# First half of the inputs loaded into an empty buffer, first weights ahead of it, first block computed chunk by chunk

**Profiler page.** One profiled execution on the slowest core, in us unless ns is written; L12 is line 12 of the kernel. 1 busy time (PEld: TensorE's weight loads), 2 busy tenths in 40 slices (PEclk: granted clock), 3 DMA queues, 4 the chain that ended last, 5 costly groups with the idle time before them and its releaser, 6 DMA issues. The chain is left out here.

```text
span 3121.4 us, 38348 instructions
## 1 busy us (share of the span) xinstructions
PE 2970.8 (95%) x14480; PEld 2500.8 (80%) x14480; DVE 1666.8 (53%) x2032; ACT 1198.3 (38%) x1498; POOL 289.0 (9%) x329
## 2 busy tenths in 40 slices
PE   5999999999999999999999999899999998998696
PEld 4888888888888888888788788799899887776475
DVE  3337344342335535333256556757576526999874
ACT  2325322532224432442122222344454425666553
POOL 4000000000000000001100000022332200000000
PEclk9999999999999999999999999999999999999898
DMA  4222334354332234445724224246545457655200
GB/s 138 95 94 97 101 129 150 130 196 141 113 101 96 96 103 147 142 162 168 187 55 109 55 55 121 76 117 159 155 129 152 143 203 235 221 190 179 78 24 11
DMA packets 254498, 394.13 MB, mean 126 GB/s; under 512 B 19248, under 2 KB 183376, under 8 KB 254240
## 3 DMA queue, kind: packets, MB, share of 16 engines
q1 hardware_dynamic: 221088, 286.83, 30.0%
q0 software_dynamic: 30928, 105.30, 10.1%
q10 hardware_dynamic: 2352, 0.17, 0.2%
HBM read 306.25 MB, written 86.00 MB: 126 GB/s over the span
## 5 line engine op out<-in xcount | busy, mean ns | idle before, releaser
L162 DVE TENSOR_TENSOR ws<-raw,ws 128x1024 fp32r<-128x1024 f32 x272 | 322.4, 1222 | 752.0 <-ACT ws L157 751.8
L157 ACT CAST ws<-raw 128x1024 fp32r<-128x1024 f32 x272 | 273.9, 1052 | 829.5 <-PE acc L392 769.8
L390 PE MATMUL acc<-x,ws 128*128 128x512 f32 x1152 | 449.7, 390 | 32.4 <-DVE ws L162 32.4
L392 PE MATMUL acc<-x,ws 128*128 128x512 f32 x1152 | 448.7, 389 | 0.0
L391 PE MATMUL acc<-x,ws 128*128 128x512 f32 x1152 | 448.6, 389 | 0.0
L390 PE MATMUL acc<-h,ws 128*128 128x512 f32 x1024 | 399.2, 390 | 0.0
L392 PE MATMUL acc<-h,ws 128*128 128x512 f32 x1024 | 398.4, 389 | 0.0
L391 PE MATMUL acc<-h,ws 128*128 128x512 f32 x1024 | 398.3, 389 | 0.0
L390 PEld LDWEIGHTS acc<-x,ws 128*128 128x128 f32 x1152 | 216.6, 188 | 77.9 <-issue 32.8
L391 PEld LDWEIGHTS acc<-x,ws 128*128 128x128 f32 x1152 | 216.6, 188 | 45.4 <-issue 0.5
L392 PEld LDWEIGHTS acc<-x,ws 128*128 128x128 f32 x1152 | 216.5, 188 | 45.1
(11 more groups left out here) (188 smaller groups left out, 5054.2 us busy)
## 6 DMA issues: line engine op xcount, KB each, us to landing
raw<-in_w_units SPq DMA_DIRECT2D x272, 512.0 KB, 3.8
h<-s_scr SPq DMA_DIRECT2D x256, 256.0 KB, 5.1
s_scr<-tmp POOLq DMA_DIRECT2D x128, 256.0 KB, 4.0
h<-a_scr SPq DMA_DIRECT2D x64, 512.0 KB, 6.4
raw<-in_late_units SPq DMA_DIRECT2D x51, 512.0 KB, 4.7
a_scr<-raw POOLq DMA_DIRECT2D x48, 512.0 KB, 4.9
ri_scr<-stage POOLq DMA_DIRECT2D x32, 512.0 KB, 6.2
ri<-ri_scr POOLq DMA_DIRECT2D x16, 1024.0 KB, 7.6
```

The lines of the kernel that those rows point to most:

```text
L157: nc.scalar.copy(dst[0], m.raw[:, k, :]).then_inc(s.hi_done, 1)
L162: nc.vector.tensor_tensor(dst[1], m.raw[:, k, :], dst[0].bitcast(F32), ALU.subtract).then_inc(s.lo_done, 1)
L390: nc.tensor.matmul(out, stationary[0], moving[0], start=start, stop=False)
L392: return nc.tensor.matmul(out, stationary[1], moving[0], start=False, stop=stop)
```

**Timings so far.**

| what | value |
|---|---|
| median of 3 executions | 3135.2 us (3129.78 to 3137.33) |
| the profiled execution: its time, its span | 3123.41 us, 3121.4 us |
| TensorE matmuls busy | 2970.8 us, 95% of the span |
| VectorE, ScalarE busy | 53%, 38% |
| idle before the first matmul | 32.4 us |

**Reference program.**

```python
B, IN, HID, D, N = (4096, 2048, 2048, 512, 4)   # the batch here is 1024
def enc(W1, b1, g, be, W2, b2):
    h = gelu(_ln(x @ W1.T + b1, g, be), approximate=False)
    return (h @ W2.T + b2).reshape(Bsz, N, D)
sr = enc(er_W1, er_b1, er_g1, er_be1, er_W2, er_b2)
si = enc(ei_W1, ei_b1, ei_g1, ei_be1, ei_W2, ei_b2)
...
```

**Change tried.** The eight input units of the first half are loaded straight into `pre`, each with a semaphore of its own and no wait. The queue's order becomes: weight unit 0, inputs 0 and 1, weight unit 1, inputs 2 to 7, then the weights of the second block. ScalarE and VectorE cut in the order of `FIRST_CUTS`. In the first block TensorE waits for each input unit before that unit's two chunks (six matmuls), instead of for all. ScalarE's and VectorE's wait for the constants moves behind the first cuts.

```diff
+    for b in range(2):
+        for k in range(2):
+            if b:
+                sp.wait_ge(s.lo_done, FIRST_CUTS.index(("w", k)) + 1)
+            sp.dma_start(m.raw[:, k, :], io.w_units[2 * b + k]).then_inc(s.raw_loaded[k], 16)
+            for n in range(0 if k == 0 else 2, 2 if k == 0 else X_UNITS):
+                if b == 0:
+                    sp.dma_start(first_x(m, n), io.x_units[n]).then_inc(s.x_loaded[n], 16)
...
-    for q in range(4):
-        pair(q, io.x_units, 2 * q)
...
+FIRST_CUTS = [("w", 0)] + [("x", n) for n in range(4)] + [("w", 1)] + [("x", n) for n in range(4, X_UNITS)]
+def first_x(m, n):
+    return m.pre[:, bass.ts(n, UNIT)]
...
 def encoder_scalar(nc, act, io, m, s):
+    for kind, n in FIRST_CUTS:
+        if kind == "w":
+            cut_hi(nc, act, m, s, X_UNITS // 2, w_slot(m, 0, n), n)
+        else:
+            act.wait_ge(s.x_loaded[n], 16)
+            nc.scalar.copy(x_slot(m, n)[0], first_x(m, n)).then_inc(s.hi_done, 1)
+    act.wait_ge(s.consts_loaded, 32)
...
 def encoder_vector(nc, dve, io, m, s):
+    for at, (kind, n) in enumerate(FIRST_CUTS):
+        dst = w_slot(m, 0, n) if kind == "w" else x_slot(m, n)
+        dve.wait_ge(s.hi_done, at + 1)
+        nc.vector.tensor_tensor(dst[1], m.raw[:, n, :] if kind == "w" else first_x(m, n), dst[0].bitcast(F32),
+                                ALU.subtract).then_inc(s.lo_done, 1)
+    dve.wait_ge(s.consts_loaded, 32)
...
             def unit(b, phase, with_x, k):
-                pe.wait_ge(s.lo_done, q * 2 + (k + 1))
+                first = half == 0 and job == JOBS[0] and isinstance(b, int) and b == 0
+                pe.wait_ge(s.lo_done, FIRST_CUTS.index(("w", k)) + 1 if first else q * 2 + (k + 1))
                 for c in range(UC):
+                    if first and c % 2 == 0:
+                        pe.wait_ge(s.lo_done, FIRST_CUTS.index(("x", (UC * k + c) // 2)) + 1)
```

More of the change, by code:

```diff
@@ L129, in pair @@
         for k in range(2):
-            if not isinstance(q, int) or q >= 1:
-                sp.wait_ge(s.lo_done, q * 2 + (k - 1))
+            sp.wait_ge(s.lo_done, q * 2 + (k - 1))
             sp.dma_start(m.raw[:, k, :], src[first + k]).then_inc(s.raw_loaded[k], 16)
-    for q in range(4):
-        pair(q, io.x_units, 2 * q)
+    for b in range(2):
[6 more added lines that the diff above has]
+                    sp.dma_start(first_x(m, n), io.x_units[n]).then_inc(s.x_loaded[n], 16)
     for half in range(HALVES):
@@ L141, in encoder_loads @@
             if job != "W2i":
-                with sp.Fori(0, BLOCKS[job]) as b:
+                with sp.Fori(2 if half == 0 and job == JOBS[0] else 0, BLOCKS[job]) as b:
                     load(b, 0)
@@ L155, in cut_hi @@
 def cut_hi(nc, act, m, s, uses, dst, k):
-    act.wait_ge(s.raw_loaded[k], (uses + 1) * 16)
+    act.wait_ge(s.raw_loaded[k], (uses - (X_UNITS // 2 - 1)) * 16)
     nc.scalar.copy(dst[0], m.raw[:, k, :]).then_inc(s.hi_done, 1)
@@ L2065, in name_semaphores @@
     s.x_sum = one("x_sum")
+    s.x_loaded = [one("x_loaded" + str(n)) for n in range(X_UNITS)]
     s.y_done = one("y_done")
@@ L2181, in _ @@
             act.dma_start(m.table[:, :], io.mean_of_hid).then_inc(s.consts_loaded, 16)
-            act.wait_ge(s.consts_loaded, 32)
             encoder_scalar(nc, act, io, m, s)
@@ L2191, in _ @@
         def _(dve):
-            dve.wait_ge(s.consts_loaded, 32)
             encoder_vector(nc, dve, io, m, s)
```

**Outcome.** Faster: a run takes 0.96% less time than it did.

| what | before | after |
|---|---|---|
| median, run side by side | 3133.0 us (4 runs, 3129.8 to 3137.3) | 3103.0 us (4 runs, 3101.7 to 3105.2) |
| ratio to before, 95% interval | | 0.9904 (0.9887 to 0.9921) |
| profiled execution: time, span | 3123.4 us, 3121.4 us | 3101.7 us, 3100.0 us |
| first product | 32.40 us | 9.03 us |
| first product of the second block | 44.73 us | 22.01 us |

The kernel became faster by 30 us, 0.96%; 20 us were forecast, and 3103.0 us lies under the range of 3108 to 3124 us.

The account below looks back on a forecast made before the run. The prediction took TensorE to bound the kernel from its first product on. Starting the second block near 23.5 us instead of 44.4 us gains about 21 us, cut to 20 us for gathers: 3115 us, range 3108 to 3124 us.

Parts of the forecast that it names:

- this mechanism: Lead-in before TensorE's first product: start at about 10 us instead of 32.4, second block near 23.5 instead of 44.4 us.
- TensorE's chain: From the first product to the end: what is saved in the lead-in should reach the end nearly whole, 20 us.
- Wrong step 1: Lead-in loads: ten units, 5.2 MB, at an estimated 320 GB/s, in at about 19 us, last cut at 21.5 us.
- Wrong step 2: End of first block: last cut at 21.5 us, six more products to about 23 us; second block near 23.5 us.
- Wrong step 3: Lead-in: a little taken off for gathers in the same DMA engines, from about 21 us to 20 us.
- Wrong step 4: Whole kernel: the time before, 3135.2 us, from which the forecast took the gain of 20 us.
- The rival that was named: First block: transfers at 173 GB/s, products at slow pace, second block near 36 us, about 3127 us; within 0.3% given 0.10.

**Why the prediction was right in kind and short in size.**

**Cause of the gain: shown.** The kernel is faster because TensorE gives its first product at 9.03 us in place of 32.40 us, and the second block starts at 22.0 us in place of 44.7. With the first block's loads and cuts as changed, but TensorE held back until 32.42 us, the kernel took 3128.0 us, 0.9998 of the time before (0.9989 to 1.0007); without the hold, 3102.0 us beside 3129.4 on the same chip. The prediction named this mechanism, and that TensorE's chain carries the gain on: its next wait, for the first tile of the scores, begins at 1500.9 us against 1524.0, 23.1 us earlier.

**Both parts were needed.** With the early loads alone (TensorE waits for all first cuts) the kernel took 3116.0 us, 13.9 us under before. With the chunks alone (two transfers under way at most) it took 3119.4 us, 10.5 us under before. Two smaller parts of the change were not tried alone, the new order of the queue and the later wait for the constants. In the trace of before, ScalarE's first cut starts at 6.58 us, released by the load of a constant table; after the change it starts at 5.00 us, released by its own unit.

**Wrong step 1: the rate of the transfers.** The prediction estimated 320 GB/s, between a stretch's 173 and a slice's 388, and had ten units in at 19 us. They moved at 374 to 419 GB/s for eight slices of 1.9 us on end: the last input had landed by 17.2 us and was cut at 19.7 us, not 21.5. The 173 GB/s had been no rate of the DMA engines at all, but the loads' wait for the cuts: with two transfers under way at most, slices of 261 GB/s or less came back after the first pair, with the same gathers beside them. The Trainium skill, "DMA: Bandwidth & Descriptors", section "Anatomy of one DMA — SWDGE (gpsimd) path", splits a transfer issued by GpSimd into some 2 us that don't depend on its size and its bytes at 436 GB/s. By that, one 512 KB unit would take an estimated 3.2 us; the input units here, which SyncE issues, took 3.7 us to landing in the median of the trace before. The rate of the queued units lies under the Trainium skill's 436 GB/s.

**Wrong step 2: what ends the first block.** The prediction let it end with the last cut and six more products, at 23 us, and started the second block at 23.5. With the inputs coming that fast, TensorE was busy for 12.87 of 13.0 us, so the block ended 13.0 us after its start: 9.03 + 13.0 = 22.0 us (the start itself had been put at about 10 us). The two steps, with the 44.7 us instead of 44.4 of before, make 22.7 us instead of 21.

**Wrong step 3: the allowance for the gathers.** The prediction took off about 1 us "for gathers in the same DMA engines". No row bore it out: the transfers ran at some 400 GB/s with the gathers beside them. What the gathers cost was not measured by itself. Together the sum for the lead-in was 20 us where the traces show 22.7 to 23.1.

**Wrong step 4: the time that the gain was taken from.** The forecast is 3135.2 - 20, with 3135.2 us the median of three executions. All 44 executions of the kernel before, in all comparisons, have a median of 3129.4 us. So of the 12 us between the forecast and the measured 3103.0 us, about 6 lie in this term and 3 in the lead-in. Some 4 us are left.

**These 4 us are not settled.** The medians moved by 30 us in the first comparison and by 27.3 us in a second one on one chip, whose interval, 22 to 30 us, holds the lead-in's 23. For mere spread between executions speaks that the time goes with TensorE's mean granted clock. Of 40 executions of before for which it is on record, the five at 0.982 took 3123.1 to 3127.5 us and the five at 0.978 took 3133.5 to 3134.4. In the seven traces, too, the time from the second block to the end goes largely with the clock, and the changed kernel and the one before lie among each other:

| trace | second block to the end | mean granted clock |
|---|---|---|
| changed kernel, second trace | 3075.0 us | 0.982 |
| before, first trace | 3076.7 us | 0.981 |
| changed kernel, first trace | 3078.0 us | 0.980 |
| TensorE held back | 3078.6 us | 0.980 |
| early loads alone | 3079.9 us | 0.980 |
| before, second trace | 3079.5 us | 0.979 |
| chunks alone | 3082.8 us | 0.978 |

Which of the two brings the other, a lower clock the longer time or longer waits the lower clock, no run shows.

Against it, every kernel with an early start gained more than its second block moved: 13.9 us for 11.0 with the early loads alone, 10.5 for 7.9 with the chunks alone, 27.3 for 22.7 with both. Each of these excesses is within its interval, but that of the first comparison, 30 us with 24.8 as the lower end, is not. And at one mean clock, 0.980, fourteen executions of before have a median of 3128.9 us and five of the changed kernel 3102.8, still 26 us apart. Both traced executions of before took less than the median, 3123.4 and 3126.5 us, so where one of 3130 us or more spends its time no trace shows. Whether a real part of 3 to 4 us lies behind the lead-in stays open.

**The range was too narrow upon too few times.** It was built about one median of three executions, 3135.2 us, with the mechanism's own doubt on top. The profiled execution of before, 3123.4 us, lay 6 us under the lowest of those three, and thirty executions in the two later comparisons had medians of 3129.9 and 3129.4 us. A spread of 14 us between executions of one kernel was on view, and the range gave it no room on the low side.

**The rival that was named did not come.** It had the transfers at 173 GB/s beside the gathers and all groups of six products at the pace of the first, for 3127 us. Neither happened. But with two transfers under way at most both came in part: the products fell back to the slow pace after a wait of 4.28 us.

**What to carry to other kernels.**

When loads pass through a small ring of buffers, a low transfer rate at the start may be nothing but the loads waiting for the buffers' readers: look for a large buffer that is written late, and put the first loads there without waits. Queue first what the first product needs, and let that product start on one chunk; early loads alone (13.9 us) and chunks alone (10.5 us) each gave about half or less of the 27 us. On an engine that is then busy without a break (here to its next wait, at 1524 us) a microsecond of lead-in saved reaches that wait whole, and the estimate is the engine's start plus the length of its own work, unless a chunk comes later than that.

**What the runs showed of the hardware that was not expected.**

**At the start of a program a granted clock of 1.00 is no reading.** TensorE's first products start 0.43 us apart and take 0.63 us each, later ones 0.23 us apart and 0.39 us. How many are slow varies: in the two traces of before six and then nine. The windows give a granted clock of 1.00, the level of 2.4 GHz, for these products, as from 32.40 to 35.10 us in the first trace of before. But in each of the seven traces the list of clock levels has no entry for this time. It begins with the level 1.00 where the pace changes: at 35.27 us in the first trace of before, whose first product at the fast spacing starts at 35.41 us, at 36.70 us in the second (36.76), and at 12.46 us in the changed kernel's (12.54). Where nothing is listed, the windows show 1.00. In the run with two transfers under way at most, TensorE did nothing from 20.7 to 25.0 us, and its next six products were as slow as the first ones; there the list has the lower level. Windows of that run (stretch, length, busy time of PE, PEld, DVE, ACT and POOL, granted clock, DMA share, GB/s):

```profile
21.00:25.00 4.00, 0.00 (x0) 0.01 (x1) 1.83 (x2) 1.04 (x1) 3.08 (x4) 0.98 0.71 213
25.00:27.70 2.70, 2.68 (x6) 1.93 (x7) 1.23 (x1) 1.04 (x1) 2.09 (x3) 0.50 0.60 184
27.70:29.50 1.80, 1.80 (x7) 1.17 (x6) 0.07 (x1) 1.05 (x1) 1.50 (x2) 0.85 0.64 111
```

The granted clock falls to 0.50, 1.2 GHz, for six products in 2.7 us, the same length as the six at the start of the kernel before, for which the windows said 1.00. So at the start of a program the pace of the products tells the level, and the granted clock of a window does not. The Trainium skill, "TensorE: Matmul & The Clock Gate", section "Wait — 56ns, not 53.3ns?", gives 426.7 ns from start to start for a matmul of this width on the cold array and 215.7 ns on the warm one; the 0.43 us agree, the 0.23 us are a little longer.

**Waits too short to matter.** In the same run the waits of 0.69 to 1.52 us before the products at 19.07, 30.71, 33.61 and 36.79 us were followed by products of 0.39 to 0.50 us. The wait of 1.52 us before 13.09 us fell into the slow start and tells nothing. Only the wait of 4.28 us brought the slow pace back.
